# A Householder step whose scalars come from one operation over four planes

## The diff under test

Q (kept negated, as NQ), B, the two alternating rows x and two planes of ones lie in one tile of six planes, so that column q of four planes in a row is one operand of four elements. One VectorE operation, norm times (sign - 1/2) times these four elements plus four sums, gives beta (negated), the argument of the reciprocal c, and the two factors Bv and Qv; the four sums stand in one tile and are zero, the sum of squares and the two dot products. The separate operations for flipped, minus_bv, beta and diff go, a scaling by -1 makes beta, and the pivot is updated from the norm. The sums of squares of the rest of the row (the tail) are made in 7 steps and no longer in 126, and their effect moves to the eigenvector part, as a compare and one more multiplication. Copies of Q later on take a factor of -1.

```diff
-        BQ = sbuf("BQ", [N, 2, N])
-        xrow = [sbuf(f"xrow{i}", [N, N]) for i in range(2)]
+        planes = sbuf("planes", [N, 6, N])
+        xrow, Bm, NQ = [planes[:, 1, :], planes[:, 4, :]], planes[:, 2, :], planes[:, 3, :]
+        four_planes = (slice(0, 4), slice(2, 6))
+        at_beta, at_x, at_B, at_Q = (0, 3), (1, 2), (2, 0), (3, 1)
         inv_gam, gam_rep = sbuf("inv_gam", [N, N]), sbuf("gam_rep", [N, N])
-        prod, upd = sbuf("prod", [N, 3]), sbuf("upd", [N, 2])
+        prods, upd = [sbuf(f"prods{i}", [N, 5]) for i in range(2)], sbuf("upd", [N, 2])
         hc = sbuf("hc", [N, 16])
-        at_most, half_turned, flipped, minus_bv, minus_c, step_y, beta_big = (hc[:, i:i + 1] for i in range(7))
-        diff = hc[:, 8:10]
+        not_negative, c, step_y, beta_big = (hc[:, i:i + 1] for i in range(4))
+        turned, reflected = hc[:, 4:8], [hc[:, 8:12], hc[:, 12:16]]
 ...
+        tails, kept = sbuf("tails", [N, 7]), sbuf("kept", [N, 7])
 ...
 
             for k in range(NSTEP):
                 q = k + 1
-                act.wait_ge(x_ready, k + 1)
+                sums = prods[k % 2]
                 if q < SUMS_ON_VECTOR:
+                    act.wait_ge(x_ready, k + 1)
                     act.activation(junk_a[:, q:N], xrow[k % 2][:, q:N], ACT.Square, scale=2.0, accum_out=sumsq4[:, :])\
                         .then_inc(sumsq_done, 1)
-                act.activation(junk_t[:, q + 1:N], xrow[k % 2][:, q + 1:N], ACT.Square, accum_out=tail[:, :])
+                if q % CUT == CUT - 1:
+                    act.wait_ge(x_ready, k + 1)
+                    act.activation(junk_t[:, q + 1:N], xrow[k % 2][:, q + 1:N], ACT.Square,
+                                   accum_out=tails[:, q // CUT:q // CUT + 1]).then_inc(tails_set, 1)
                 act.wait_ge(sumsq_done, k + 1)
-                act.activation(sumsq[:, :], sumsq4[:, :], ACT.Copy, scale=0.25).then_inc(tail_and_sum_set, 1)
+                act.activation(sums[:, at_x[k % 2]:at_x[k % 2] + 1], sumsq4[:, :], ACT.Copy, scale=0.25).then_inc(sum_set, 1)
                 if k % RESCALE == RESCALE - 1:
                     act.wait_ge(w_ready, k + 1)
-                    act.activation(prod[:, 1:2], prod[:, 2:3], ACT.Copy, scale=inv_gam[:, k:k + 1]).then_inc(prod_set, 1)
+                    act.activation(sums[:, at_Q[k % 2]:at_Q[k % 2] + 1], sums[:, 4:5], ACT.Copy, scale=inv_gam[:, k:k + 1])\
+                        .then_inc(prod_set, 1)
 ...
-                z = 2 if k % RESCALE == RESCALE - 1 else 1
+                z = 4 if k % RESCALE == RESCALE - 1 else at_Q[k % 2]
                 pe.wait_ge(w_ready, k + 1)
-                pe.matmul(bank_y[k % 2][:, q:N], prod[:, z:z + 1].broadcast_to([N, N]), BQ[:, 0, q:N], start=True, stop=True)\
+                pe.matmul(bank_y[k % 2][:, q:N], prods[k % 2][:, z:z + 1].broadcast_to([N, N]), Bm[:, q:N], start=True, stop=True)\
                     .then_inc(y_done, 1)
 ...
-            step(v.tensor_copy(Q, ident[:, :]))
+            step(v.tensor_scalar(NQ, ident[:, :], -1.0, None, ALU.mult))
 ...
+            for i in range(2):
+                v.memset(prods[i][:, at_beta[i]:at_beta[i] + 1], 0.0)
+                v.memset(planes[:, 5 * i, :], 1.0)
 ...
-                z = 2 if rescale else 1
+                column = lambda a, at: a[:, at[k % 2]:at[k % 2] + 1]
+                sums, images, w = prods[k % 2], reflected[k % 2], planes[:, four_planes[k % 2], q]
                 if k > 0:
-                    at_Q = update_Q(before, k - 1)
+                    at_NQ = update_Q(before, k - 1)
                 if q >= SUMS_ON_VECTOR:
                     v.wait_ge(x_ready, k + 1)
                     v.scalar_tensor_tensor(AU[:, q:N], x_q, 4.0, x_q, ALU.mult, ALU.mult, accum_out=sumsq4[:, :])\
                         .then_inc(sumsq_done, 1)
                 if k > 0:
                     update_B(before, k - 1)
-                    v.wait_ge(hh_own, at_Q)
+                    v.wait_ge(hh_own, at_NQ)
                 else:
                     v.wait_ge(x_ready, 1)
-                v.scalar_tensor_tensor(zt[:, q:N], Q[:, q:N], gamma if rescale else 1.0, x_q, ALU.mult, ALU.mult,
-                                       accum_out=prod[:, z:z + 1]).then_inc(w_ready, 1)
+                z = sums[:, 4:5] if rescale else column(sums, at_Q)
+                v.scalar_tensor_tensor(zt[:, q:N], NQ[:, q:N], gamma if rescale else 1.0, x_q, ALU.mult, ALU.mult, accum_out=z)                    .then_inc(w_ready, 1)
                 if k > 0 and k % RESCALE == 0:
                     v.wait_ge(gamma_set, k // RESCALE)
-                at_g = own(v.scalar_tensor_tensor(at_most, inv_gam[:, k:k + 1], -ZERO, pivot, ALU.mult, ALU.is_gt))
+                at_sign = own(v.scalar_tensor_tensor(not_negative, inv_gam[:, k:k + 1], -ZERO, pivot, ALU.mult, ALU.is_le))
                 if k > 0:
                     v.wait_ge(B_updated, k)
-                own(v.scalar_tensor_tensor(dxs[:, q:N], Bm[:, q:N], 1.0, x_q, ALU.mult, ALU.mult, accum_out=prod[:, 0:1]))
-                v.wait_ge(hh_own, at_g)
-                at_half = own(v.scalar_tensor_tensor(half_turned, at_most, -0.5, pivot, ALU.add, ALU.mult))
-                v.wait_ge(tail_and_sum_set, k + 1)
-                at_signs = own(v.scalar_tensor_tensor(flipped, tail[:, :], NONE, at_most, ALU.is_le, ALU.not_equal))
+                own(v.scalar_tensor_tensor(dxs[:, q:N], Bm[:, q:N], 1.0, x_q, ALU.mult, ALU.mult,
+                                           accum_out=column(sums, at_B)))
+                v.wait_ge(hh_own, at_sign)
+                at_turned = own(v.scalar_tensor_tensor(turned, not_negative.broadcast_to([N, 4]), -0.5, w, ALU.add, ALU.mult))
                 if k >= H:
                     done = slice(2 * (k - H), 2 * (k - H) + 2)
                     own(v.reciprocal(gam_rep[:, done], inv_gam[:, done]))
+                v.wait_ge(w_ready, k + 1)
+                v.wait_ge(sum_set, k + 1)
+                if rescale:
+                    v.wait_ge(prod_set, k // RESCALE + 1)
+                v.wait_ge(hh_own, at_turned)
                 v.wait_ge(norm_done, k + 1)
-                v.wait_ge(hh_own, at_half)
-                at_bv = own(v.scalar_tensor_tensor(minus_bv, norm2[:, :], half_turned, sumsq[:, :], ALU.mult, ALU.subtract))
-                v.wait_ge(hh_own, at_signs)
-                ins = v.scalar_tensor_tensor(beta, flipped, -0.5, norm2[:, :], ALU.add, ALU.mult)
-                beta_made = (beta_set, k // RESCALE + 1) if rescale else (hh_own, own_count + 1)
+                at_images = own(v.scalar_tensor_tensor(images, turned, norm2[:, :], sums[:, 0:4], ALU.mult, ALU.add))
+                own(v.scalar_tensor_tensor(pivot, norm2[:, :], column(turned, at_beta), pivot, ALU.mult, ALU.add))
+                v.wait_ge(hh_own, at_images)
+                at_c = own(v.reciprocal(c, column(images, at_x)))
+                v.wait_ge(y_done, k + 1)
+                ins = v.tensor_scalar(beta, column(images, at_beta), -1.0, None, ALU.mult)
                 if rescale:
                     ins.then_inc(beta_set, 1)
                 else:
-                    own(ins)
-                v.wait_ge(hh_own, at_bv)
-                own(v.reciprocal(minus_c, minus_bv))
-                v.wait_ge(*beta_made)
-                at_pivot = own(v.tensor_tensor(pivot, pivot, beta, ALU.subtract))
-                v.wait_ge(y_done, k + 1)
-                if rescale:
-                    v.wait_ge(prod_set, k // RESCALE + 1)
-                at_diff = own(v.scalar_tensor_tensor(diff, BQ[:, :, q], beta, prod[:, 0:2], ALU.mult, ALU.subtract))
-                v.wait_ge(hh_own, at_pivot)
-                at_step = own(v.scalar_tensor_tensor(junk_v[:, q:N], y, minus_c, x_q, ALU.mult, ALU.mult, accum_out=step_y))
+                    at_inv_gam = own(ins)
+                v.wait_ge(hh_own, at_c)
+                at_step = own(v.scalar_tensor_tensor(junk_v[:, q:N], y, c, x_q, ALU.mult, ALU.mult, accum_out=step_y))
                 if k % RESCALE == RESCALE - 2:
+                    v.wait_ge(hh_own, at_inv_gam)
                     own(v.reciprocal(gam_rep[:, k + 1:k + 2], inv_gam[:, k + 1:k + 2]))
-                v.wait_ge(hh_own, at_diff)
-                v.scalar_tensor_tensor(upd[:, :], diff, -1.0, minus_c.broadcast_to([N, 2]), ALU.mult, ALU.mult)\
-                    .then_inc(upd_ready, 1)
+                v.scalar_tensor_tensor(upd[:, :], images[:, at_B[k % 2]:at_B[k % 2] + 2], -1.0, c.broadcast_to([N, 2]),
+                                       ALU.mult, ALU.mult).then_inc(upd_ready, 1)
                 v.wait_ge(hh_own, at_step)
-                v.scalar_tensor_tensor(nxt[:, q:N], x_q, step_y, y, ALU.mult, ALU.add).then_inc(x_ready, 1)
-            at_Q = update_Q(x_q, k)
+                v.scalar_tensor_tensor(nxt[:, q:N], x_q, step_y, y, ALU.mult, ALU.subtract).then_inc(x_ready, 1)
 ...
+            v.wait_ge(tails_set, 7)
```

(74 more changed lines are left out.)

## What the kernel has to compute

```python
def _L1_gnn_ref(features, A, W1, b1, W2, b2):
    deg = jnp.sum(A, axis=0) + jnp.sum(A, axis=1) - jnp.diagonal(A)
    d_inv_sqrt = jnp.where(deg > 0, jax.lax.rsqrt(deg), 0.0)
    L = jnp.diag(deg) - A
    L_norm = d_inv_sqrt[:, None] * L * d_inv_sqrt[None, :]
    _, U = jnp.linalg.eigh(L_norm)
    agg = jnp.einsum('mn,bnd->bmd', U.T, features)
    h = jax.nn.relu(agg @ W1 + b1)
    out = h @ W2 + b2
    return jnp.einsum('nm,bmd->bnd', U, out)

x = _layernorm(x + _L0_gnn_ref(x, adj, ...), axis=-1)
x = _layernorm(x + _L1_gnn_ref(x, adj, ...), axis=-1)
x = _layernorm(x + _L2_gnn_ref(x, W, adj, bias), axis=-1)
x = _layernorm(x + _L3_gnn_ref(x, mask, Wqkv, Wo), axis=-1)
```

## Baseline

| what | value |
|---|---|
| time, median of 3 runs | 449.37 us (448.5 to 449.39) |
| profiled execution | 449.02 us, span of its slowest core 447.0 us |
| VectorE (DVE) busy in the span | 417.8 us, 93% |
| TensorE, ScalarE (ACT), GpSimd (POOL) busy | 246.0, 161.2, 89.5 us |
| the next row x (L891), 126 times | first start 12.1 us, last start 287.5 us |
| the tail sum on ScalarE (L302), 126 times | 31.2 us, and 23.5 us for the read of its accumulator |
| the sum of squares on ScalarE (L300), 63 times | 17.8 us |

### One profiled run, no edit

How to read it: one execution, slowest core, us unless ns; L and a number is a source line. 1 busy time by engine, 2 the same in 40 slices (tenths; PEclk the granted TensorE clock), 3 DMA queues, 4 the chain that set the end, 5 groups by cost and what they waited for, 6 DMA issues and landing times.

```text
span 447.0 us, 6576 instructions; the slowest of 8 cores (444.4 to 447.0 us)
## 1 busy us (share of the span) xinstructions
PE 246.0 (55%) x1026; PEld 194.9 (44%) x1026; DVE 417.8 (93%) x3319; ACT 161.2 (36%) x739; POOL 89.5 (20%) x169
## 2 busy tenths in 40 slices
PE   3345555555553344444333333369787675588993
PEld 1234334444442333323222222227686665577882
DVE  5999999999999999999999999999889999995887
ACT  2343343443443344333223232265434331006343
POOL 5222222222222222222322232100000000010312
PEclk9999999999999999999999999997778996599997
DMA  7500000000000000000000000000000000000001
GB/s 185 134 2 0 1 2 0 1 1 1 1 1 2 1 1 1 0 1 1 1 2 1 1 1 1 1 1 0 1 1 0 2 1 0 1 1 1 1 1 48
DMA packets 5151, 4.50 MB, mean 10 GB/s; under 512 B 466, under 2 KB 4084, under 8 KB 5108
## 3 DMA queue, kind: packets, MB, share of 16 engines
q1 hardware_dynamic: 5108, 4.08, 3.4%
HBM read 3.56 MB, written 0.52 MB: 9 GB/s over the span
## 4 chain that ended last, share of the span: by engine, by line
DVE 74%; PE 12%; POOL 6%; ACT 4%; issue 4%; DVEq 0%; POOLq 0%; ACTq 0%
DVE xrow L891 7%; DVE hc L867 6%; DVE junk_v L884 6%; POOL norm L444 5%; DVE hc L882 4%; PE bank L586 4%; DVE BQ L822 4%; DVE BQ L826 4%; ACT junk_a L300 3%; DVE hc L876 3%; DVE zt L850 3%; DVE terms L1102 2%; DVE dxs L857 2%; DVE upd L888 2%; DVE polys L1107 2%
## 5 line engine op out<-in xcount | busy, mean ns | idle before, releaser
L553 PE MATMUL bank<-BQ,prod 128*128 128x127 f32 (+62 forms) x252 | 86.9, 442 | 154.0 <-DVE zt L850 154.0
L553 PEld LDWEIGHTS bank<-BQ,prod 128*128 128x128 f32 x252 | 63.1, 311 | 182.3 <-DVE zt L850 181.3
L444 POOL TENSOR_TENSOR norm<-sumsq,half_col 128x1 f32<-128x1 f32 x126 | 72.6, 576 | 206.4 <-ACT junk_a L300 112.0
L302 ACT ACTIVATE junk_t<-xrow 128x126 f32<-128x126 f32 (+62 forms) x126 | 31.2, 247 | 78.9 <-DVE xrow L891 78.8
L586 PE MATMUL bank<-hid,WihT 128*128 128x128 f32 (+3 forms) x144 | 44.4, 471 | 10.7 <-DVE hid L967 9.6
L300 ACT ACTIVATE junk_a<-xrow 128x127 f32<-128x127 f32 (+62 forms) x63 | 17.8, 283 | 80.9 <-DVE xrow L891 79.8
L586 PEld LDWEIGHTS bank<-hid,WihT 128*128 128x128 f32 x144 | 32.8, 252 | 19.4 <-DVE hid L967 11.1
L336 ACT ACTIVATE gates<-bank,b_col 128x128 f32<-128x128 f32 (+3 forms) x72 | 27.1, 425 | 27.7 <-PE bank L593 21.3
L826 DVE SCALAR_TENSOR_TENSOR BQ<-xrow,upd,BQ 128x127 f32<-128x127 f32 (+62 forms) x126 | 35.2, 279 | 0.0
L891 DVE SCALAR_TENSOR_TENSOR xrow<-xrow,hc,bank 128x127 f32<-128x127 f32 (+62 forms) x126 | 35.2, 279 | 0.0
L822 DVE SCALAR_TENSOR_TENSOR BQ<-xrow,upd,BQ 128x127 f32<-128x127 f32 (+62 forms) x126 | 35.1, 279 | 0.0
(11 more groups left out here) (398 smaller groups left out, 692.7 us busy)
## 6 DMA issues: line engine op xcount, KB each, us to landing
xs<-in_x SPq DMA_DIRECT2D x2, 256.0 KB, 3.6
out<-wnat SPq DMA_DIRECT2D x4, 128.0 KB, 1.9
W_sb<-in_L_gnn_W SPq DMA_DIRECT2D x1, 192.0 KB, 2.8
Wqkv_sb<-in_L_gnn_Wqkv SPq DMA_DIRECT2D x1, 192.0 KB, 2.6
Wg_sb<-in_L_gnn_Wg SPq DMA_DIRECT2D x2, 64.0 KB
W_sb<-in_L_gnn_W SPq DMA_DIRECT2D x2, 64.0 KB, 2.3
adj_sb<-in_adj SPq DMA_DIRECT2D x1, 64.0 KB, 1.8
Wo_sb<-in_L_gnn_Wo SPq DMA_DIRECT2D x1, 64.0 KB, 2.7
```

The lines of the kernel that those rows point to most:

```text
L302: act.activation(junk_t[:, q + 1:N], xrow[k % 2][:, q + 1:N], ACT.Square, accum_out=tail[:, :])
L444: pool.tensor_tensor(norm2[:, :], sumsq4[:, :], half_col[:, :], ALU.pow).then_inc(norm_done, 1)
L553: pe.matmul(bank_y[k % 2][:, q:N], prod[:, z:z + 1].broadcast_to([N, N]), BQ[:, 0, q:N], start=True, stop=True)\
```

## Forecast, written ahead of the run

The prediction took a chain through 126 steps, not VectorE's total work, to bound the kernel. About 7 us saved after the norm, against about 0.7 us of added costs, gave 443.2 us, range 440.6 to 445.8 us.

## Measured

Run time went up by 1.1%.

The changed kernel takes 454.57 us (median of 4 runs, 453.91 to 454.76) against 449.38 us before: a ratio of 1.0114, 95% interval 1.009 to 1.0138. It is slower by about 5.2 us, where 443.2 us was forecast. In some executions two or four cores show a lower granted clock (0.91 in the one such trace) and the time is 2 to 3 us longer: 7 of 13 of the kernel before that stand beside the experiments (median of all 451.24 us, the other six 448.9 to 449.5 us), 5 of 10 of the kernel in which only the waits are reordered, and none of the rest.

The account below looks back on a forecast made before the run.

Parts of the forecast that it names:

- the new operation starts after the norm as the old one did: Start of each step's chain: the four-plane operation takes the place of L867, which started at 60.48 us after the norm's 60.43.
- the norm alone decide in each step: In each of 126 steps the norm on GpSimd ends last, at 60.43 us in the step shown, and VectorE then goes on.
- The shorter way from the first operation to the product with y: After the norm on VectorE: start of the product falls from 0.55 to 0.49 us, saving about 0.055 us a step, 7 us.
- work which leaves ScalarE and VectorE ahead of the norm is worth nothing: Tail sums leaving ScalarE and the flipped-sign operation leaving VectorE are off the chain; nothing was given for them.
- The 0.7 us for fills, the extra operation and the rescaling steps: Cost of four fills before the first row, one small eigenvector operation and waiting in 31 rescaling steps: about 0.7 us together.
- The late rescaled dot product: ScalarE delivers it 0.05 us before L867; 0.3 us delay in 31 steps would cost 9.3 us, giving about 452 us.

## Review

### Why the prediction was wrong

**The main cause.** The kernel became slower because the wait for the norm, which ends last in most steps, moved off the operation that uses it into a separate wait instruction of VectorE's sequencer. The first operation after the norm started in the mean 0.055 us after GpSimd's end before the change and 0.175 us after it (0.035 and 0.143 us in the steps where nothing but the norm was late): 14.9 us over 125 steps, more than the 9.8 us that the shorter way from there to the next row saves. With the waits alone put in another order, so that the norm's wait rides on the operation again, the same operations took 447.2 us in the median, and 445.2 to 446.2 us in the shorter five of ten executions, instead of 454.6; with the waits besides cut to two (three in steps that rescale) they took 443.4 us. The kernel before, with its two waits exchanged and nothing else changed, went from 449.4 to 456.8 us.

**The step that failed: that the new operation starts after the norm as the old one did.** The prediction let the four-plane operation take the place of the first operation after the norm, 0.05 us behind it, without a term for that wait. It counted operations and their results, but not the waits in front of the new operation: four or five where there were two, and the norm's last in the list. The diff shows that list, and the chain of waits after shows its price: 0.04 us, 0.05 us in the sequencer and 0.06 us. Nor did the norm alone decide in each step, as the prediction had it: before the change the first operation started within 0.04 us of the norm's end in 75 of 126 steps; in nearly all others the separate wait for VectorE's own earlier result came late, so that the mean was 0.055 us.

The Trainium skill says in "Perfetto Trace Analysis", section "Identifying Dependency Chains", that an instruction which waits on several engines may have separate semaphore instructions ahead of it with the further conditions. The trace agrees: DVEq L881, the wait for the norm in the chain of the changed kernel, is such an instruction, 0.05 us long. The same page, section "Per-engine timelines", has a VectorE operation wait in a queue of its own after the sequencer has pushed it, and a sequencer-only instruction wait on the sequencer, which goes to the next one afterwards. The gaps here fit that: 0.03 us when the operation carries the wait, 0.11 to 0.14 us when a wait instruction does.

**The shorter way from the first operation to the product with y, forecast at 0.055 us a step, was right in mechanism and too small.** It went from 0.547 to 0.462 us in the mean, 0.085 us, and the way to the next row from 0.872 to 0.794 us, 9.8 us in all where 6.9 us were forecast. The forecast put the product with y at 0.49 us after the first operation; it starts at 0.46 us, as the reciprocal begins at 0.27 us instead of 0.28 and takes 0.15 us instead of 0.17.

**That work which leaves ScalarE and VectorE ahead of the norm is worth nothing held.** VectorE's busy time fell by 16.0 us, ScalarE's by 25.1 us (161.2 to 136.1), and the way from the next row to the start of the norm stayed at 0.70 us. Over all steps VectorE stood idle for 8.0 us before the norm's end, where it had been 1.7 us.

**The 0.7 us for fills, the extra operation and the rescaling steps** were about right: 0.1 us ahead of the first step, 0.1 us behind the last one, and 0.6 us more of extra gap in the steps that rescale, which are part of the 14.9 us. The late rescaled dot product, named as the way to a slower kernel, was not the cause: the gap after the norm was 0.206 us in the 31 steps that rescale and 0.164 us in the others, 1.3 us in all. It came forward only when the order of waits was mended: 0.228 against 0.066 us, until one wait instruction less stood behind the copy (0.117 against 0.074 us).

That the kernel with two waits lands at 443.4 us, beside the forecast 443.2 us, doesn't make the sum right; that agreement is luck. Its saving from the first operation to the next row is larger than forecast (9.7 us), and 3.7 us of it are given back in the gap after the norm.

### What to carry to other kernels

When operations are merged, their waits are merged too, and on a chain that is bound by latency the number of waits and the place of the last one belong in the sum. Let the semaphore that comes last ride on the operation, put those that are long satisfied elsewhere, and leave out what a later wait already implies. In the chain of waits, a short sequencer entry at the line of a wait, between the producer and the consumer, is the sign to look for.

### What was not expected of the hardware

An operation of VectorE that carries the wait itself started 0.03 to 0.04 us after GpSimd's result, though the engine had stood idle, as long as nothing else was late; behind one wait instruction with one condition it took 0.11 us, behind one with two conditions 0.14 us, and behind two in a row after ScalarE's copy 0.24 us. The number of conditions goes with the length of a wait instruction within one kernel too: the one ahead of the norm's in the changed kernel (L880) runs 0.02 us in 95 steps, where it has one condition, and 0.05 to 0.06 us in the 31 that rescale, where it has two.
